# A two-layer convolution, attention and expert kernel: the first layer norm's output written by ScalarE instead of VectorE

## The chip, the cores and the metric

The kernel runs on all 8 cores of one Trainium2 chip. The metric is the device time, in microseconds (us), of the slowest core; lower is better. Each core has a TensorE (matrix products), a VectorE, a ScalarE, a GpSimd and a SyncE, which here only issues transfers. The engines run their own instruction lists in order and wait for one another through semaphores. In the profile they are called PE (PEld for its weight loads), DVE, ACT, POOL and SP.

## What is computed

Layer 0 takes an image `x` of shape 4 x 64 x 64 x 128: two 3 x 3 convolutions with a gate give `c3`, causal attention over the 4096 pixels of an image gives `mh`, and `x + c3 + mh` goes on. Layer 1 treats the pixels as tokens `t`:

```python
    t = _to_tokens(x)
    t = t + _L1_attn_ref(_ln_t(t))
    t = t + _L1_ffn_ref(_ln_t(t), ...)

    def _ln_t(v, eps=1e-5):
        m = jnp.mean(v, axis=-1, keepdims=True)
        s = jnp.var(v, axis=-1, keepdims=True)
        return (v - m) / jnp.sqrt(s + eps)

    def _L1_attn_ref(x):
        scores = jnp.einsum('btd,bsd->bts', x, x)
        return jnp.einsum('bts,bsd->btd', scores, x)
```

`_L1_ffn_ref` routes the tokens of each image to 64 small experts (a top 8 of the gate for each expert) and adds their outputs back. The change touches only the first `_ln_t`. The attention of layer 1 has no softmax, so with `z = _ln_t(t)` it equals `z (z^T z)`: the kernel needs the 128 x 128 matrix `G = z^T z` and the transposed `z`.

## The kernel before

Two cores share an image; each holds all 4096 tokens and 128 channels through layer 0, in 8 **groups** of 512 tokens (`GROUPS`, `GT`), a group being 4 **tiles** of 128 tokens (`NT`). A program called `PLAN` (lines 136 to 260) writes one list of steps; every engine walks through the same list and issues its own part of each step, so the place of a step in `PLAN` is its place in every engine's queue. `attention_steps` puts the steps of earlier and later groups beside the units of score work `("exp", g, u)` of the current group `g`, by the shares in `PLACES`; the convolution's steps are spread between them.

In a unit TensorE forms 512 columns of scores (L791, `qm` and `kst`), ScalarE takes their exponential (L1126, `ex`), and TensorE multiplies them with the values (L818, `vs`) in batches of four units, two units behind. Beside this, TensorE forms the scores of the next group once more (L769) for the row maxima that VectorE takes (L1345, `mpart`). When those are complete, VectorE, TensorE and ScalarE fold the maximum into `qm` of the next group (L1354, L1360, the fold on L843, L1366, L1116, L1376), without which `exp` of the next group can't start. Five PSUM banks are handed round (`ring_bank`): a bank is written again when the engine named in `read_of` has read its last content.

Once a group's attention is ready (`mix`, L1402, writes the tokens `T`), its first layer norm follows in three steps, `stats`, `z` and `gram`, which stand some 60%, 75% and 87.5% through the units of the next group. `stats(g)`: VectorE takes mean and variance (L1410, L1415), GpSimd the power -1/2 (L1680, L1683) into `rs[:, g % 2, 1, :]`. `z(g)` (L1434): VectorE waits for that power and for the transposes of the group before, and writes the four tiles of `zr` (L1421), with a signal `z_out` after the last. `gram(g)`: TensorE waits for `z_out`, forms `z^T z` (L851) and transposes the tiles (L843); VectorE adds the product to `G` (L1449), ScalarE copies the transposes to `zt` (L1141). For the last group all three stand at the very end, behind `copy(7)` and `mix(7)`, with 20 idle products on TensorE (`stay_warm`, L680) to bridge the wait.

The second stage begins when `G`, `zt` and `T` of group 7 are done (lines 877 to 879): `lin` (L888) multiplies `zt` with `G`, VectorE adds and takes the second layer norm, ScalarE (L1156) and GpSimd (L1714) write it, in the same form as in the change; the gate, the experts and the output follow. Expert weights come by SyncE's transfers, which wait for buffers (lines 634 to 655).

Of the kernel before, what the change touches and what calls it, by code (L numbers as in the profile page):

```python
# [28 lines left out]
ALU = mybir.AluOpType  # L29
ACT = mybir.ActivationFunctionType  # L30
# [6 lines left out]
GROUPS = 8  # L37
# [8 lines left out]
NT = GT // 128  # L46
# [216 lines left out]
def program(nc, x_cm, x_nat, w1, w2, wqkv, columns, w3, b3, gate_wt,  # L263
# [20 lines left out]
    def sb(name, shape, dt=F32, c=None):  # L284
        return (c or attctx).enter_context(nc.sbuf_tensor(name, shape, dt))

    def semaphore(name):
        return ctx.enter_context(nc.semaphore(name))

    def signal(name, unit=1):  # L290
        return Signal(semaphore(name), unit)

    with ctx:
# [23 lines left out]
        zt = sb("zt", [128, TOK], c=keep)  # L317
        T = sb("T", [128, TOK // 128, C], c=keep)
# [5 lines left out]
        mv = sb("mv", [128, LS, NT, 2], c=keep)  # L324
        rs = sb("rs", [128, LS, 4, NT], c=keep)
        zr = sb("zr", [128, NT, C], c=keep)
# [129 lines left out]
        mmm = signal("misc_products")  # L456
# [14 lines left out]
        t_half = signal("t_first_half")  # L471
        t_out, ct_out = signal("t_out"), signal("x_plus_c3")
        st1, mv1, ve1, rs1 = (signal(n) for n in ("ln1_stats", "ln1_mean_var", "ln1_var_eps", "ln1_rstd"))
        z_out, gram_out, zt_out = (signal(n) for n in ("z_out", "gram_out", "z_transposed"))

        cmm_index = {k: n for n, k in enumerate(conv_order)}
        midx = {k: n for n, k in enumerate(misc_order)}
# [31 lines left out]
        def ring(key):  # L509

            return ps[:, bank_of[key], :]
# [504 lines left out]
        def _(act):  # L1016
# [112 lines left out]
            def copy(g):  # L1129
# [5 lines left out]
                    act.wait_ge(mmm.sem, mmm.at(k))  # L1135
                act.activation(asb[:, :], pvbank, ACT.Copy).then_inc(a_out.sem, 1)

            def turned(g):

                act.wait_ge(mmm.sem, mmm.at(midx[("zt", g)]))  # L1140
                act.activation(zt[:, GT * g:GT * g + GT], ring(("zt", g)), ACT.Copy).then_inc(zt_out.sem, 1)  # L1141
# [1 line left out]
            stages = {"w1_sums": w1_sums, "w2": w2_own, "w2_sums": w2_sums, "small": small, "ready": ready,  # L1143
                      "exp_x": exp_x, "high_x": high_x, "copy_m": copy_m, "high_c": high_c, "tanh": tanh, "qkv": qkv,
                      "foldhigh": foldhigh, "exp": exponentials,
                      "copy": copy, "gram": turned}
            for st in PLAN:
                if st[0] in stages:
                    stages[st[0]](*st[1:])
# [53 lines left out]
        def _(dve):  # L1203
# [211 lines left out]
                    ins = dve.bn_aggr(mv[:, g % 2, r, :], stat[:, r, :])  # L1415
                ins.then_inc(mean.sem, 1)

            def normalised(g, out_tiles, out_sig):

                for r in range(NT):  # L1420
                    ins = dve.tensor_scalar(out_tiles[r], T[:, NT * g + r, :], mv[:, g % 2, r, 0:1],  # L1421
                                            rs[:, g % 2, 1, r:r + 1], ALU.subtract, ALU.mult)
                ins.then_inc(out_sig.sem, 1)

            def stats(g):

                dve.wait_ge(t_out.sem, t_out.at(g))
                if g:
                    dve.wait_ge(mv1.sem, mv1.at(g - 1))
                if g >= 2:  # L1430
                    dve.wait_ge(z_out.sem, z_out.at(g - 2))
                statistics(g, st1, mv1)

            def z(g):  # L1434

                dve.wait_ge(rs1.sem, rs1.at(g))
                k = midx[("zt", (g - 1) % GROUPS)]
                if g:
                    dve.wait_ge(mmm.sem, mmm.at(k))
                normalised(g, [zr[:, r, :] for r in range(NT)], z_out)  # L1440

            def gram(g):

# [96 lines left out]
            for h, before in enumerate((ALU.is_gt, ALU.is_ge)):  # L1540
                rows = slice(E * h, E * h + E)
                ins = dve.tensor_tensor(cmp[rows, :, :], other[rows, :].unsqueeze(1).broadcast_to([E, 8, 8]),
                                        own[rows, :].unsqueeze(2).broadcast_to([E, 8, 8]), before)
# [19 lines left out]
            for k in range(PAIRS):  # L1563
                here = slice(GT * k, GT * k + GT)
                dve.scalar_tensor_tensor(out=p[:, here], in0=left[:, here], scalar=GONE / 2, in1=probs[:, here],
                                         op0=ALU.is_lt, op1=ALU.mult).then_inc(p_out, 1)
# [49 lines left out]
            for h in range(2):  # L1616
                rows = slice(E * h, E * h + E)
                dve.scalar_tensor_tensor(out=oo[rows, h, :], in0=ps[rows, 4, 0:CH], scalar=sums[rows, 3:4],
                                         in1=fbr[rows, :], op0=ALU.mult, op1=ALU.add).then_inc(oo_out, 1)
# [186 lines left out]
```

## Time and profile before

| what | us |
| --- | --- |
| median of 3 runs | 405.58 (404.66 to 406.05) |
| the profiled execution, its own time | 406.82 |
| its span on the slowest core, core 3 (first to last instruction) | 404.8 |
| spans of the 8 cores | 401.1 to 404.8 |
| busy on core 3: PE / DVE / ACT / POOL | 356.8 / 269.7 / 177.9 / 131.5 |

The profiled execution took 1.24 us more than the median, and 2.0 us of its time lie outside the span. Times in the trace are us from the span's start on core 3. In a timeline a row gives start, duration, engine, line, tiles written and read, how many equal instructions it merges, and in brackets how long the engine had been idle and what ended that. In the chain of waits each piece is followed back from the end of the program to what released it. Matmuls overlap, so TensorE's busy time is not its time at full rate.

### The profile page before, as it was taken

The page shows a single profiled execution, that of the slowest core. Times are in us where ns is not written, and L with a number is a line of the kernel's source. Part 1 is how long each engine was busy: PE and PEld are TensorE (multiplying, and loading weights), DVE is VectorE, ACT ScalarE, POOL GpSimd, SP SyncE. Part 2 cuts the span into 40 slices and gives each one's busy share as a digit, 9 for nine tenths or more (in the row PEclk, how much of TensorE's full clock was granted, in tenths as well). Part 3 has the DMA queues.
Part 4 walks back from the last instruction along what each step waited for, and adds up shares of the span by engine and source line. Part 5 has one row for each costly group of instructions (what it writes and reads, how often), then busy time and mean ns, then how long its engine had stood idle before and what let it go on. Part 6 is the DMA issues. An engine that isn't in the chain of part 4 may idle for free. (4 is left out here: it accounts for less than half of the span.)

```text
span 404.8 us, 6470 instructions; the slowest of 8 cores (401.1 to 404.8 us)
## 1 busy us (share of the span) xinstructions
PE 356.8 (88%) x2398; PEld 260.2 (64%) x2398; DVE 269.7 (67%) x608; ACT 177.9 (44%) x305; POOL 131.5 (32%) x147
## 2 busy tenths in 40 slices
PE   4656798899999999899999979989988868999986
PEld 2456788788988887786775755644634655385225
DVE  4999956584956957857958868979731367482023
ACT  2433416355425344444446536556577216931001
POOL 0464486777863343240230220200210026500000
PEclk9768799999999999999999999999999996999999
DMA  7710111100000000001000009709700091539952
GB/s 167 187 47 2 33 34 32 50 2 2 0 2 2 27 2 26 2 0 28 1 2 26 2 0 309 238 0 300 245 2 0 17 285 48 208 109 319 316 193 104
DMA packets 8031, 34.09 MB, mean 84 GB/s; under 512 B 1344, under 2 KB 1984, under 8 KB 4800
## 3 DMA queue, kind: packets, MB, share of 16 engines
q1 hardware_dynamic: 8000, 33.68, 26.7%
q8 instruction: 19, 0.31, 0.3%
q14 instruction: 12, 0.10, 0.1%
HBM read 32.62 MB, written 1.05 MB: 83 GB/s over the span
## 5 line engine op out<-in xcount | busy, mean ns | idle before, releaser
L1126 ACT ACTIVATE ex<-ps 128x512 f32<-128x512 f32 (+1 forms) x136 | 75.0, 586 | 63.4 <-PE ps L791 47.5
L695 PE MATMUL ps<-cp,w2s 128*128 128x256 f32 (+2 forms) x624 | 94.3, 288 | 4.5 <-issue 2.5
L1345 DVE TENSOR_REDUCE mpart<-ps 128x1 f32<-128x512 f32 (+2 forms) x144 | 86.1, 637 | 17.3 <-PE ps L769 16.8
L695 PEld LDWEIGHTS ps<-cp,w2s 128*128 128x128 f32 x624 | 85.3, 193 | 11.4 <-issue 6.0
L791 PE MATMUL ps<-qm,kst 128*128 128x512 f32 (+2 forms) x144 | 53.4, 400 | 3.7 <-DVE qm L1376 2.9
L769 PE MATMUL ps<-kst,qst 128*128 128x512 f32 (+2 forms) x144 | 56.3, 407 | 0.4 <-ACT ex L1126 0.3
L695 PE MATMUL ps<-xp,w1s 128*128 128x256 f32 (+1 forms) x252 | 40.7, 316 | 8.7 <-DVE xp L1281 7.1
L695 PEld LDWEIGHTS ps<-xp,w1s 128*128 128x128 f32 x252 | 36.7, 213 | 13.9 <-issue 7.9
L818 PE MATMUL ps<-ex,vs 128*17 128x512 f32 (+2 forms) x288 | 38.4, 562 | 3.5 <-ACT ex L1126 3.5
L791 PEld LDWEIGHTS ps<-qm,kst 128*128 128x128 f32 x144 | 26.4, 188 | 17.4 <-ACT ex L1126 8.5
L769 PEld LDWEIGHTS ps<-kst,qst 128*128 128x128 f32 x144 | 26.7, 189 | 16.1 <-ACT ex L1126 6.4
L1655 POOL TENSOR_TENSOR p<-p 128x256 f32<-128x256 f32 x24 | 21.3, 889 | 36.9 <-ACT p L1078 36.9
L1680 POOL TENSOR_SCALAR rs<-mv 128x4 f32<-128x4 f32 x8 | 1.8, 228 | 96.3 <-issue 86.4
L1078 ACT ACTIVATE p<-ps 128x512 f32<-128x512 f32 x24 | 14.3, 595 | 33.4 <-PE ps L695 29.2
L1667 POOL TENSOR_TENSOR c<-p 128x512 f32<-128x512 f32 x8 | 12.2, 1526 | 26.8 <-DVE p L1303 26.8
L1656 POOL TENSOR_TENSOR p<-p 128x256 f32<-128x256 f32 x24 | 19.4, 806 | 0.0
L1303 DVE SCALAR_TENSOR_TENSOR p<-ps,cols,p 128x512 f32<-128x512 f32 x16 | 11.9, 747 | 9.6 <-POOL p L1656 7.4
L408 POOL TENSOR_TENSOR z2t<-T 128x512 f32<-128x512 f32 x7 | 8.1, 1156 | 27.8 <-DVE T L1298 19.9
L1156 ACT ACTIVATE z<-T,rs 128x128 f32<-128x128 f32 x28 | 11.6, 485 | 7.2 <-DVE rs L1505 7.2
L818 PEld LDWEIGHTS ps<-ex,vs 128*17 128x17 f32 x288 | 5.0, 95 | 12.9 <-ACT ex L1126 7.6
L1281 DVE TENSOR_TENSOR xp<-zt,xp 128x1280 fp32r<-128x1280 f32 (+1 forms) x7 | 11.0, 1574 | 3.1 <-ACT xp L1069 3.1
L1384 DVE TENSOR_TENSOR xn<-ps,xn 128x512 f32<-128x512 f32 x8 | 5.5, 684 | 11.0 <-PE ps L843 11.0
(201 smaller groups left out, 602.3 us busy)
## 6 DMA issues: line engine op xcount, KB each, us to landing
wa<-in_f SPq DMA_DIRECT2D x15, 1024.0 KB, 12.0
late<-in_f SPq DMA_DIRECT2D x3, 1024.0 KB, 9.1
xn<-in_x_nat SPq DMA_DIRECT2D x8, 256.0 KB, 3.2
zt<-in_f SPq DMA_DIRECT2D x2, 1024.0 KB, 7.7
T<-in_f SPq DMA_DIRECT2D x2, 1024.0 KB, 8.3
xi<-in_x_cm SPq DMA_DIRECT2D x6, 320.0 KB, 3.0
T<-in_w SPq DMA_DIRECT2D x1, 1152.0 KB, 10.6
left<-in_f SPq DMA_DIRECT2D x1, 1024.0 KB, 8.7
```

The source lines that it names most:

```text
L695: mm = pe.matmul(acc[:, a, dst, :], w[:, wi, dy, form, lo:lo + C], x[:, xi_, src, form, :], start=(m == wi == xi_ == 0), stop=(m >= HALF - ...
L769: mm = pe.matmul(bank[:, 0:w], qst[:, g % 2, 128 * r:128 * r + 128], kst[:, GT * c:GT * c + w], start=True, stop=(c < g))
L791: mm = pe.matmul(bank[:, at:at + w], kst[:, 128 * i:128 * i + 128], qm[:, g % 2, q0:GT], start=True, stop=not diag)
L818: mm = pe.matmul(pvbank[QUAD * q:QUAD * q + VW, q0:GT], vs[:, i, :], e[:, at:at + w], start=(i < 4 and not (g == 0 and i > 0)), stop=(i >= ...
L1078: act.activation(mc, conv_bank((k, g, "sum")), ACT.Copy).then_inc(m_copied.sem, 1)
L1126: act.activation(ex[:, n % ESL, 0:w], ring(("exp", g, u))[:, 0:w], ACT.Exp).then_inc(e_out.sem, 1)
L1156: ins = act.activation(z2[:, 128 * tile:128 * tile + 128], T[:, tile, :], ACT.Identity, bias=rs[:, n % LS, 2, r:r + 1], scale=rs[:, n % LS ...
L1303: ins = dve.scalar_tensor_tensor(out=(sg if k == "c2b" else ya).rearrange("p (n a) -> p a n", a=2), in0=own, scalar=cols[:, col:col + 1], ...
L1345: dve.tensor_reduce(mpart[:, g % 2, r, c:c + 1], ring(st)[:, 0:w], AX.X, ALU.max).then_inc(smax.sem, 1)
L1655: pool_e.tensor_tensor(ms[:, 0:GT // 2], mc[:, 0:GT // 2], mc[:, GT // 2:], ALU.add)
L1656: pool_e.tensor_tensor(ms[:, GT // 2:], mc[:, 0:GT // 2], mc[:, GT // 2:], ALU.subtract).then_inc(m_added.sem, 1)
L1667: pool_e.tensor_tensor(c3[:, GT * g:GT * g + GT], ya, sg, ALU.mult).then_inc(c3_out.sem, 1)
```

## The change

GpSimd's power is as before. VectorE's step `z(g)` shrinks to one instruction of four elements a row, which writes minus mean times power into `rs[:, g % 2, 2, :]` and signals `sh1`. ScalarE gets a step `z(g)`, at the same place in the list, which waits for `sh1` and for the transposes of the group before, and writes the four tiles as power times token plus that shift. `z_out` is now signalled by ScalarE.

```diff
--- before.py
+++ after.py
@@ -471,6 +471,7 @@
         t_half = signal("t_first_half")
         t_out, ct_out = signal("t_out"), signal("x_plus_c3")
         st1, mv1, ve1, rs1 = (signal(n) for n in ("ln1_stats", "ln1_mean_var", "ln1_var_eps", "ln1_rstd"))
+        sh1 = signal("ln1_shift")
         z_out, gram_out, zt_out = (signal(n) for n in ("z_out", "gram_out", "z_transposed"))
 
         cmm_index = {k: n for n, k in enumerate(conv_order)}
@@ -1135,6 +1136,16 @@
                     act.wait_ge(mmm.sem, mmm.at(k))
                 act.activation(asb[:, :], pvbank, ACT.Copy).then_inc(a_out.sem, 1)
 
+            def z(g):
+
+                act.wait_ge(sh1.sem, sh1.at(g))
+                if g:
+                    act.wait_ge(mmm.sem, mmm.at(midx[("zt", g - 1)]))
+                for r in range(NT):
+                    ins = act.activation(zr[:, r, :], T[:, NT * g + r, :], ACT.Identity, bias=rs[:, g % 2, 2, r:r + 1],
+                                         scale=rs[:, g % 2, 1, r:r + 1])
+                ins.then_inc(z_out.sem, 1)
+
             def turned(g):
 
                 act.wait_ge(mmm.sem, mmm.at(midx[("zt", g)]))
@@ -1143,7 +1154,7 @@
             stages = {"w1_sums": w1_sums, "w2": w2_own, "w2_sums": w2_sums, "small": small, "ready": ready,
                       "exp_x": exp_x, "high_x": high_x, "copy_m": copy_m, "high_c": high_c, "tanh": tanh, "qkv": qkv,
                       "foldhigh": foldhigh, "exp": exponentials,
-                      "copy": copy, "gram": turned}
+                      "copy": copy, "z": z, "gram": turned}
             for st in PLAN:
                 if st[0] in stages:
                     stages[st[0]](*st[1:])
@@ -1415,13 +1426,6 @@
                     ins = dve.bn_aggr(mv[:, g % 2, r, :], stat[:, r, :])
                 ins.then_inc(mean.sem, 1)
 
-            def normalised(g, out_tiles, out_sig):
-
-                for r in range(NT):
-                    ins = dve.tensor_scalar(out_tiles[r], T[:, NT * g + r, :], mv[:, g % 2, r, 0:1],
-                                            rs[:, g % 2, 1, r:r + 1], ALU.subtract, ALU.mult)
-                ins.then_inc(out_sig.sem, 1)
-
             def stats(g):
 
                 dve.wait_ge(t_out.sem, t_out.at(g))
@@ -1434,10 +1438,8 @@
             def z(g):
 
                 dve.wait_ge(rs1.sem, rs1.at(g))
-                k = midx[("zt", (g - 1) % GROUPS)]
-                if g:
-                    dve.wait_ge(mmm.sem, mmm.at(k))
-                normalised(g, [zr[:, r, :] for r in range(NT)], z_out)
+                dve.scalar_tensor_tensor(out=rs[:, g % 2, 2, :], in0=mv[:, g % 2, :, 0], scalar=-1.0,
+                                         in1=rs[:, g % 2, 1, :], op0=ALU.mult, op1=ALU.mult).then_inc(sh1.sem, 1)
 
             def gram(g):
```

The order of instructions shows the same places on each engine. On ScalarE, around `z(3)` (in the units of group 4; `ex` are the exponentials, `zt` the copy of `gram(3)`, `p` the convolution's and `fh` the fold's), before:

```order
L1126 ACTIVATE ex<-ps 128x512 x9
L1089 ACTIVATE p<-p 128x512
L1126 ACTIVATE ex<-ps 128x512 x5
L1141 ACTIVATE zt<-ps 128x512
L1078 ACTIVATE p<-ps 128x512
L1126 ACTIVATE ex<-ps 128x512
L1126 ACTIVATE ex<-ps 128x256
L1116 ACTIVATE fh<-qv 128x512
L1126 ACTIVATE ex<-ps 128x512 x2
```

and now (line numbers below the change are higher):

```order
L1127 ACTIVATE ex<-ps 128x512 x9
L1090 ACTIVATE p<-p 128x512
L1127 ACTIVATE ex<-ps 128x512 x3
L1145 ACTIVATE zr<-T,rs 128x128 x4
L1127 ACTIVATE ex<-ps 128x512 x2
L1152 ACTIVATE zt<-ps 128x512
L1079 ACTIVATE p<-ps 128x512
L1127 ACTIVATE ex<-ps 128x512
L1127 ACTIVATE ex<-ps 128x256
L1117 ACTIVATE fh<-qv 128x512
L1127 ACTIVATE ex<-ps 128x512 x2
```

The four `zr` instructions stand three exponentials into the former run of five, behind a wait for VectorE; two exponentials and `zt` follow them. On ScalarE at the end of the first stage, around `z(7)`, before:

```order
L1126 ACTIVATE ex<-ps 128x512 x26
L1141 ACTIVATE zt<-ps 128x512
L1126 ACTIVATE ex<-ps 128x512 x2
L1126 ACTIVATE ex<-ps 128x256
L1136 ACTIVATE asb<-ps 128x512
L1141 ACTIVATE zt<-ps 128x512
L1156 ACTIVATE z<-T,rs 128x128 x7
```

and now:

```order
L1127 ACTIVATE ex<-ps 128x512 x22
L1145 ACTIVATE zr<-T,rs 128x128 x4
L1127 ACTIVATE ex<-ps 128x512 x4
L1152 ACTIVATE zt<-ps 128x512
L1127 ACTIVATE ex<-ps 128x512 x2
L1127 ACTIVATE ex<-ps 128x256
L1137 ACTIVATE asb<-ps 128x512
L1145 ACTIVATE zr<-T,rs 128x128 x4
L1152 ACTIVATE zt<-ps 128x512
L1167 ACTIVATE z<-T,rs 128x128 x7
```

`z(6)` stands among the last exponentials of group 7, with four units and three diagonal ones behind it, and `z(7)` between the copy of the last attention (`asb`) and `zt`, where ScalarE had nothing. On VectorE around `z(3)` (`xn` is the step `ct`, `mpart` the maxima, `G` the sum of `gram`), before:

```order
L1345 TENSOR_REDUCE mpart<-ps 128x1 x2
L1384 TENSOR_TENSOR xn<-ps,xn 128x512
L1345 TENSOR_REDUCE mpart<-ps 128x1
L1421 TENSOR_SCALAR zr<-T,mv,rs 128x128 x4
L1345 TENSOR_REDUCE mpart<-ps 128x1 x2
L1449 TENSOR_TENSOR G<-ps,G 128x128
L1354 TENSOR_REDUCE nm<-mpart 128x4
L1360 COPY dg<-nm 128x4x2
L1345 TENSOR_REDUCE mpart<-ps 128x1 x2
L1366 TENSOR_TENSOR qv<-ps,qv 128x512
```

and now:

```order
L1356 TENSOR_REDUCE mpart<-ps 128x1 x2
L1395 TENSOR_TENSOR xn<-ps,xn 128x512
L1356 TENSOR_REDUCE mpart<-ps 128x1
L1441 SCALAR_TENSOR_TENSOR rs<-mv,rs 128x4
L1356 TENSOR_REDUCE mpart<-ps 128x1 x2
L1451 TENSOR_TENSOR G<-ps,G 128x128
L1365 TENSOR_REDUCE nm<-mpart 128x4
L1371 COPY dg<-nm 128x4x2
L1356 TENSOR_REDUCE mpart<-ps 128x1 x2
L1377 TENSOR_TENSOR qv<-ps,qv 128x512
```

One small instruction stands where the four tiles stood; nothing else moves on VectorE. On TensorE, GpSimd and SyncE no instruction is added, removed or moved.

## Rows read from the trace of the kernel before

**Rows 1.** The page: busy time (share of the span) and instructions of each engine.

```profile
PE 356.8 (88%) x2398; PEld 260.2 (64%) x2398; DVE 269.7 (67%) x608; ACT 177.9 (44%) x305; POOL 131.5 (32%) x147
```

**Rows 2.** Waits of TensorE, whole span: who for whom, us, times, longest.

```profile
PE ps L791 <- DVE qm L1376: 2.9, 3, 1.1
...
PE ps L851 <- DVE zr L1421: 2.3, 2, 1.3
```

**Rows 3.** Chain of waits from group 7's first layer norm on: start, us, piece.

```profile
325.48 1.16 PE ps L851 x8
...
327.81 1.14 PE ps L888 x8
...
374.75 16.50 DMA wa<-in_f
```

**Rows 4.** Chain of waits, second layer norm on ScalarE.

```profile
335.49 0.17 DVE rs L1505
335.69 1.66 ACT z L1156 x4
337.39 1.12 PE ps L902 x4
```

**Rows 5.** Timeline, VectorE's tiles and TensorE's gram of groups 0 and 2.

```profile
139.76 1.54 DVE L1421 TENSOR_SCALAR zr<-T,mv,rs 128x128 f32<-128x128 f32 x4
...
142.31 1.10 PE L851 MATMUL ps<-zr 128*128 128x128 f32 x8
...
198.35 1.11 DVE L1421 TENSOR_SCALAR zr<-T,mv,rs 128x128 f32<-128x128 f32 x4
...
202.12 1.05 PE L851 MATMUL ps<-zr 128*128 128x128 f32 x8
```

**Rows 6.** Timeline, the same of group 1.

```profile
168.22 2.03 DVE L1421 TENSOR_SCALAR zr<-T,mv,rs 128x128 f32<-128x128 f32 x4
...
170.31 1.16 PE L851 MATMUL ps<-zr 128*128 128x128 f32 x8 [1.07 <-DVE zr L1421]
```

**Rows 7.** Timeline, the same of group 3, with ScalarE's exponential before it.

```profile
227.50 0.60 ACT L1126 ACTIVATE ex<-ps 128x512 f32<-128x512 f32 x1 [1.80 <-PE ps L791]
...
227.88 1.10 DVE L1421 TENSOR_SCALAR zr<-T,mv,rs 128x128 f32<-128x128 f32 x4
...
229.04 1.16 PE L851 MATMUL ps<-zr 128*128 128x128 f32 x8
```

**Rows 8.** Timeline, the same of groups 4 and 5, with two rows on a bank.

```profile
259.12 1.11 DVE L1421 TENSOR_SCALAR zr<-T,mv,rs 128x128 f32<-128x128 f32 x4
...
260.92 1.11 PE L851 MATMUL ps<-zr 128*128 128x128 f32 x8
...
287.07 0.60 ACT L1126 ACTIVATE ex<-ps 128x512 f32<-128x512 f32 x1 [0.27 <-PE ps L791]
287.24 1.11 DVE L1421 TENSOR_SCALAR zr<-T,mv,rs 128x128 f32<-128x128 f32 x4
...
288.86 1.05 PE L851 MATMUL ps<-zr 128*128 128x128 f32 x8
...
290.55 0.48 PE L791 MATMUL ps<-qm,kst 128*128 128x512 f32 x1
```

**Rows 9.** Timeline, the same of group 6.

```profile
310.94 1.11 DVE L1421 TENSOR_SCALAR zr<-T,mv,rs 128x128 f32<-128x128 f32 x4
...
312.70 1.05 PE L851 MATMUL ps<-zr 128*128 128x128 f32 x8
```

**Rows 10.** Timeline, VectorE's tiles of group 7, at the end of the first stage.

```profile
324.31 1.12 DVE L1421 TENSOR_SCALAR zr<-T,mv,rs 128x128 f32<-128x128 f32 x4 [1.55 <-POOL rs L1683]
```

**Rows 11.** Timeline, VectorE's `qm` of group 4, behind `z(2)`.

```profile
206.16 0.75 DVE L1376 SCALAR_TENSOR_TENSOR qm<-fh,con,qv 128x512 fp32r<-128x512 f32 x1 [0.78 <-ACT fh L1116]
```

**Rows 12.** Timeline, TensorE behind a wait; a window's busy times, TensorE's clock third from last.

```profile
334.70 0.66 PE L902 MATMUL ps<-con,z 128*128 128x128 f32 x4 [2.18 <-ACT z L1156]
...
337.00:345.00 8.00, 7.61 (x31) 4.70 (x32) 5.17 (x31) 5.86 (x14) 5.62 (x9) 0.68 0.01 2
```

## The prediction, made before the changed kernel had run

> **What bounds the kernel now.** I read the page first: TensorE is busy for 88% of the span, VectorE for 67%, ScalarE for 44% [rows 1]. That invites the view that VectorE's work is worth moving to ScalarE. But the share is an average, so I went on to the waits of TensorE, the engine that the others feed. What the reader is to see there: TensorE waited for the output of this layer norm (L851 behind `zr`) at two places only, 2.3 us in all, and for `qm`, the result of VectorE's maxima and the fold behind them, at three, 2.9 us [rows 2]. These 5.2 us are what a quicker VectorE could give back around the steps that the change touches. Then I followed the chain of waits from group 7's layer norm on: the gram product at 325.48, the first product of the second stage at 327.81 and, much later, 16.50 us of expert weights are on it one after the other [rows 3]. Those weights are requested when buffers come free, behind TensorE's products, so a delay at 325.48 is a delay of the end. Last I read the timeline around each of the eight places of `z(g)`, which gives the terms of the sum.
>
> **The price of one group.** The change removes 4 tile instructions from VectorE, 1.10 to 1.12 us together where nothing disturbs them [rows 7 to 10]. It adds one instruction of four elements to VectorE, a hop to ScalarE, and four tiles there. The trace has just these three in the second layer norm, in the same forms: VectorE's shift starts at 335.49, ScalarE's first tile at 335.69, its four tiles take 1.66, and TensorE starts 0.04 after their end, at 337.39 [rows 4]. So from the start of VectorE's step to TensorE's gram it takes 0.20 + 1.66 + 0.04 = 1.90 us, against 325.48 - 324.31 = 1.17 before [rows 3, 10]. The four tiles are thus later by 0.73 us wherever TensorE waits for them. VectorE's place stays, so its step starts when it did; ScalarE must be free as well.
>
> What of the 0.73 reaches the end depends on how long the tiles lay ready before TensorE took them. New gram start = VectorE's start + 1.90, if that is later than the old one:
>
> - Group 0: 139.76 + 1.90 = 141.66, TensorE comes at 142.31 [rows 5]: nothing. Group 2: 200.25, TensorE comes at 202.12 [rows 5]: nothing. What hides it is TensorE's score and convolution work ahead of `gram`; with that gone, each would cost up to 0.73.
> - Group 1: VectorE's tiles took 2.03 there and TensorE waited 1.07 for them [rows 6]. Now 168.22 + 1.90 = 170.12 against 170.31: **-0.19**.
> - Group 3: VectorE's start gives 229.78; ScalarE's exponential before it ends at 227.50 + 0.60 = 228.10, and 1.70 more is 229.80, against 229.04 [rows 7]: **+0.76**. The tiles had been ready only just in time.
> - Group 4: 261.02 against 260.92 [rows 8]: **+0.10**. Group 5: 289.14 against 288.86 [rows 8]: **+0.28**. Group 6: 312.84 against 312.70 [rows 9]: **+0.14**. In these I take ScalarE as free when the shift arrives; an exponential in the way adds at most its 0.60.
> - Group 7: nothing hides it. 326.21 against 325.48 [rows 3, 10]: **+0.73**.
>
> **What queues behind the new wait.** On ScalarE the exponentials behind `zr` start after it. The worst case is group 5: an exponential that started at 287.07 can't start before 287.24 + 0.20 + 1.66 = 289.10, two us later. Who needs it? Its PSUM bank is written again by the scores at 290.55 [rows 8], and 289.10 + 0.60 = 289.70 is in time; the batch of products that reads it comes later still. At the convolution's copy behind `z(0)` and `z(1)` the convolution's bank is next wanted half a pass later, by the order of the program. I cost these at nothing; the cover is TensorE's lead of two or three units over ScalarE, and if it is gone each place pays up to 1.66.
>
> **VectorE's relief** is 1.11 - 0.17 = 0.94 us in each of the seven groups with work behind, 6.6 us at most. I credit nothing but group 1's 0.19. The row for this is `qm` behind `z(2)`: VectorE sat idle for 0.78 us before it, waiting for ScalarE's `fh` [rows 11]. A lead of 0.94 us that VectorE gains at `z` is lost at the next such wait. SyncE, GpSimd and TensorE issue what they did, in the order they did; the transfers shift only with what they wait for.
>
> **Sum:** -0.19 + 0.76 + 0.10 + 0.28 + 0.14 + 0.73 = **+1.82 us**. The profiled execution took 406.82, 1.24 more than the median; on its own base that is 408.64, and on the median, 405.58 + 1.82 = **407.4 us**, 0.45% slower.
>
> **Bounds of the unknown.** The tiles on ScalarE in the first stage, with VectorE and TensorE busy beside them, are not in the trace. Least: a TensorE wait that grows only in group 7, +0.73. Most: they stretch as VectorE's did in group 1, to 2.03 [rows 6]; 2.03 - 1.66 = 0.37 in six places, +2.2 on the sum. I take 1.66, since rows 4 are the same instruction beside a busy VectorE.
>
> **A rule against the change.** The row says that the four tiles take 1.66 on ScalarE and 1.11 on VectorE [rows 4, 8]. The Trainium skill (ScalarE: Activation LUTs, Rules for kernel authors) has additions and multiplications done on VectorE, not on ScalarE, as the latter is slower for each element. By that rule alone all eight places would pay; by the rows, five do, and two of those in full.
>
> **The rivals.**
>
> *Every place pays.* ScalarE is on the path everywhere, since exponentials queue behind the wait and TensorE's lead is used up: 8 x 0.73 = 5.8, **411.4 us**. For it: exponentials do queue behind the wait, by 2 us in group 5. Against it: groups 0, 2 and the bank of group 5 have 0.65, 1.87 and 0.85 us to spare [rows 5, 8].
>
> *Absorbed.* The stalls of groups 3 to 6 are made up by a wait behind them that ends with something else, and only group 7 pays: **406.3 us**. For it: 2.9 us of waits for `qm` stand behind them [rows 2]. Against it: `qm` comes by way of the fold, which TensorE transposes after `gram`, so that wait moves along.
>
> *Faster: VectorE's relief counts.* `qm` needs the last maximum, and the maxima stand behind `z` on VectorE. If it is VectorE's queue that `qm` waits for, its relief of 0.94 moves the start of three groups ahead, 2.8 of the 2.9 us [rows 2]; with group 7's 0.73 that is 405.58 - 2.8 + 0.73 = **403.5 us**. It decides if the maxima end later than ScalarE's `fh`. For it: VectorE is half as busy again as ScalarE [rows 1]. Against it: rows 11. The Trainium skill (Perfetto Trace Analysis, Identifying the Most-Contended Engine) points this way too: take the engine with the highest occupancy first. Here TensorE is that engine, and VectorE only second.
>
> *The clock.* Before the gram of group 7 TensorE would wait 1.3 [rows 2] + 0.73 = 2.0 us. In the second stage a wait of 2.18 us stands before a stretch with a granted clock of 0.68, a mixture of 2.4 and 1.2 GHz [rows 12]. If the same follows here, the products of 1.16 and 1.14 us [rows 3] take twice as long: 407.4 + 2.3 = **409.7 us**. Against it: behind today's wait of 1.3 us the gram takes 1.16, hardly more than the 1.05 of groups 5 and 6 [rows 3, 8, 9].
>
> **Chances.** The sum 0.50, absorbed 0.20, faster 0.13, the clock 0.11, every place 0.06. The range of 405.4 to 409.8 leaves out the rival that is faster and the one where every place pays, 0.19 together; its lower end lies 0.9 under the absorbed case, its upper end holds the clock and the stretched tiles (409.6). A change under about 0.3%, 1.2 us, can't be told from none. Slower than that (over 406.8) are the sum but for 0.05 of its chance, the clock and every place: 0.62. The same: 0.20 + 0.05 = 0.25. Faster: 0.13.
>
> **What would show it.** Right: 32 instructions on ScalarE write `zr`, four in about 1.66 us; TensorE's waits before L851 are some 0.9 us in group 1, 0.8 in group 3, 0.3 in group 5 and 2.0 in group 7, all for ScalarE; `qm` is waited for as long as before; VectorE is busy for some 9 to 10 us less, ScalarE for 14 to 16 more, with nothing gained from the first. Wrong: shorter waits for `qm`; a gram that waits in group 0 or 2; longer waits for exponentials in the units behind `z`; a half clock after 326.

## The result, and the profile after

The changed kernel took 408.56 us (median of 4 runs, 407.95 to 409.04); the kernel before, run beside it, 405.36. The ratio is **1.0062, 95% interval [1.0042, 1.0083]**: 2.5 us slower (405.36 x 0.0062; 1.7 to 3.4). The two medians lie 3.2 us apart, inside that interval. 407.4 had been forecast, from a sum of +1.82.

The page of the changed kernel (slowest core: 4, span 407.2 us): busy time, share of the span and instructions of each engine.

```profile
PE 355.9 (87%) x2398; PEld 259.7 (64%) x2398; DVE 261.4 (64%) x584; ACT 189.4 (47%) x337; POOL 131.7 (32%) x147
```

Against [rows 1] VectorE is busy for 8.3 us less and ScalarE for 11.5 more. The change did what it says, and an engine at 67% was relieved. The waits of TensorE (for whom, at which line: us in all, times, longest) tell what that was worth:

```profile
PE ps L852 <- ACT zr L1145: 4.1, 3, 2.4
...
PE ps L819 <- ACT ex L1127: 3.5, 8, 0.6
...
PE ps L792 <- DVE qm L1387: 2.9, 3, 1.1
...
PE ps L844 <- DVE mpart L1356: 1.2, 3, 0.6
```

Lines from 474 on have moved by one to eleven: L852 is the gram that was L851, L792 the scores that were L791. The wait for the norm's tiles is 4.1 us where it was 2.3 [rows 2]; the wait for `qm` is 2.9 us at three places, as it was. Where the 4.1 come from, in the timeline (start, us, engine, line, operation, idle before and what ended it) of groups 3 and 5:

```profile
227.98 0.15 DVE L1441 SCALAR_TENSOR_TENSOR rs<-mv,rs 128x4 f32<-128x4 f32 x1
228.17 1.65 ACT L1145 ACTIVATE zr<-T,rs 128x128 f32<-128x128 f32 x4
...
229.87 1.16 PE L852 MATMUL ps<-zr 128*128 128x128 f32 x8 [0.83 <-ACT zr L1145]
...
288.60 1.65 ACT L1145 ACTIVATE zr<-T,rs 128x128 f32<-128x128 f32 x4 [0.62 <-DVE rs L1441]
...
290.30 1.16 PE L852 MATMUL ps<-zr 128*128 128x128 f32 x8
```

From VectorE's shift to the gram it takes 229.87 - 227.98 = 1.89 us; 1.90 was forecast. The gram of group 5 takes 1.16 where it took 1.05 [rows 8]: TensorE now begins it in the moment in which the tiles arrive, where before it had them lying ready. In the kernel before its first weight load started at 288.63, 0.23 us ahead of its first product and beside the product in front of it; now load and product both start at 290.30. The end of the first stage:

```profile
323.14 0.87 DVE L1421 BATCH_NORM_STATS2 stat<-T 128x6 f32<-128x128 f32 x4
...
324.53 0.38 DVE L1426 BATCH_NORM_AGGREGATE mv<-stat 128x2 f32<-128x6 f32 x4 [0.51 <-DVE stat L1421]
...
326.46 0.17 DVE L1441 SCALAR_TENSOR_TENSOR rs<-mv,rs 128x4 f32<-128x4 f32 x1 [1.55 <-POOL rs L1685]
326.66 1.65 ACT L1145 ACTIVATE zr<-T,rs 128x128 f32<-128x128 f32 x4 [6.35 <-DVE rs L1441]
...
328.36 1.37 PE L852 MATMUL ps<-zr 128*128 128x128 f32 x8 [2.37 <-ACT zr L1145]
...
331.32 6.93 PE L889 MATMUL ps<-G,zt 128*128 128x128 f32 x40 [0.73 <-issue]
```

Two things stand here that no term of the sum had. VectorE idles for 0.51 us between the statistics and their aggregates, on the path to the gram (in the kernel before it is 0.14). And the 40 products of L889 take 6.93 us; the same 40 took 4.70 before, so TensorE ran part of them at its lower level. Windows of that stretch (length, busy times of PE, PEld, DVE, ACT and POOL, then the mean granted clock, DMA share, GB/s) show 0.82 and 0.69 from 326 to 339, a mixture of 1.2 and 2.4 GHz, and the full clock behind:

```profile
326.00:331.00 5.00, 2.23 (x12) 1.82 (x12) 0.46 (x2) 2.02 (x5) 0.43 (x1) 0.82 0.68 202
331.00:339.00 8.00, 6.93 (x40) 6.77 (x40) 5.29 (x25) 1.20 (x4) 2.34 (x5) 0.69 0.83 293
339.00:342.00 3.00, 1.55 (x12) 1.36 (x12) 2.66 (x15) 1.96 (x6) 2.25 (x3) 1.00 0.01 3
```

The waits alone don't add up to the loss, so the trace was also cut at the first gram product of each group, on all eight cores. Between those marks the cores agree within 0.1 us with few exceptions; below are medians over them, in us, of this kernel and of all that were run after it (there is no E7). "Sum" is the change of gram 0 to gram 7 against the kernel before, "measured" the ratio less 1, times the median of the kernel before beside which the kernel ran, with its interval. Executions in which one die ran longer at a lower granted clock are left out of the ratios (429.57 of E8 is such a one), and in the last session (E10 to E13) TensorE was granted less clock in the second stage on most cores of most executions and the kernel before itself took 413.79 us, so these four stand beside that number alone.

| kernel | gram 0 to 6 | gram 6 to 7 | sum | measured |
|---|---|---|---|---|
| before | 170.36 | 12.79 | | |
| the change | 171.77 | 13.99 | +2.61 | +2.5 (1.7 to 3.4) |
| E1 | 171.80 | 13.26 | +1.91 | +2.2 (1.2 to 3.0) |
| E2 | 170.39 | 13.52 | +0.76 | +0.8 (-0.4 to 1.9) |
| E3 | 171.82 | 13.99 | +2.66 | +2.8 (1.7 to 3.7) |
| E4 | 169.83 | 12.81 | -0.51, last gram +0.39 | +0.2 (-0.8 to 1.1) |
| E5 | 169.35 | 12.11 | -1.69 | **-1.7 (-2.4 to -1.0)** |
| E6 | 176.08 | 12.30 | +5.23 | one run, 413.01 on 406.48 |
| E8 | 169.68 | 12.88 | -0.59 | 405.78 and 429.57 on 406.48 |
| E9 | 171.82 | 13.61 | +2.28 | one run, 409.50 on 406.48 |
| E10 | 171.58 | 13.61 | +2.04 | one run, 414.05 on 413.79 |
| E11 | 169.02 | 12.11 | -2.02 | -1.4 (-2.5 to -0.2) |
| E12 | 169.50 | 12.79 | -0.86 | one run, 414.27 on 413.79 |
| E13 | 169.65 | 12.45 | -1.05, last gram +0.39 | +0.8 (-0.1 to 1.7) |

What the reader is to see: for the change and for E1 to E5, whatever happens behind gram 7, the measured time moves, within its interval, by what gram 7 moved. A delay of TensorE in the first stage reaches the end nearly one for one.

### The profile page after: what moved, and what is told of

Its sections match the earlier page's. It is cut to its first block and busy times, and to the rows that moved or that the text cites. A ratio compares the mean times of both kernels' runs of the same rounds, so it can differ in the third digit from the quotient of the medians.

```text
span 407.2 us, 6478 instructions; the slowest of 8 cores (402.4 to 407.2 us)
## 1 busy us (share of the span) xinstructions
PE 355.9 (87%) x2398; PEld 259.7 (64%) x2398; DVE 261.4 (64%) x584; ACT 189.4 (47%) x337; POOL 131.7 (32%) x147
## 3 DMA queue, kind: packets, MB, share of 16 engines
HBM read 32.62 MB, written 1.05 MB: 83 GB/s over the span
## 5 line engine op out<-in xcount | busy, mean ns | idle before, releaser
L1127 ACT ACTIVATE ex<-ps 128x512 f32<-128x512 f32 (+1 forms) x136 | 74.4, 585 | 56.8 <-PE ps L792 44.4
L792 PE MATMUL ps<-qm,kst 128*128 128x512 f32 (+2 forms) x144 | 53.5, 400 | 3.7 <-DVE qm L1387 2.9
L696 PE MATMUL ps<-xp,w1s 128*128 128x256 f32 (+1 forms) x252 | 39.4, 308 | 7.5 <-DVE xp L1292 6.0
L696 PEld LDWEIGHTS ps<-xp,w1s 128*128 128x128 f32 x252 | 35.5, 205 | 12.6 <-issue 6.9
L792 PEld LDWEIGHTS ps<-qm,kst 128*128 128x128 f32 x144 | 26.4, 188 | 17.4 <-ACT ex L1127 7.6
L1145 ACT ACTIVATE zr<-T,rs 128x128 f32<-128x128 f32 x32 | 13.2, 482 | 10.6 <-DVE rs L1441 10.5
```

Of the source, the lines that this page charges most:

```text
L696: mm = pe.matmul(acc[:, a, dst, :], w[:, wi, dy, form, lo:lo + C], x[:, xi_, src, form, :], start=(m == wi == xi_ == 0), stop=(m >= HALF - ...
L792: mm = pe.matmul(bank[:, at:at + w], kst[:, 128 * i:128 * i + 128], qm[:, g % 2, q0:GT], start=True, stop=not diag)
L1127: act.activation(ex[:, n % ESL, 0:w], ring(("exp", g, u))[:, 0:w], ACT.Exp).then_inc(e_out.sem, 1)
L1145: ins = act.activation(zr[:, r, :], T[:, NT * g + r, :], ACT.Identity, bias=rs[:, g % 2, 2, r:r + 1], scale=rs[:, g % 2, 1, r:r + 1])
```

## The experiments

**E1 and E2: the last group apart from the other seven.** E1 is the changed kernel with group 7's tiles back on VectorE, E2 the kernel before with group 7's alone on ScalarE. The edit of E1, in ScalarE's `z` and in VectorE's (in E2 the condition is `g < GROUPS - 1`):

```diff
+                if g == GROUPS - 1:
+                    return
...
+                if g == GROUPS - 1:
+                    for r in range(NT):
+                        ins = dve.tensor_scalar(zr[:, r, :], T[:, NT * g + r, :], mv[:, g % 2, r, 0:1],
+                                                rs[:, g % 2, 1, r:r + 1], ALU.subtract, ALU.mult)
+                    ins.then_inc(z_out.sem, 1)
+                    return
```

Expected of E1: 

> The first layer norm's output of group 7 goes back to VectorE; groups 0 to 6 stay on ScalarE. My theory: the change costs in two places, TensorE's waits for the tiles in groups 3 to 6 (some 1.4 us from the gram of group 0 to that of group 6) and the end of the first stage (a wait that is 1.1 us longer before the gram of group 7, and a fall of TensorE's granted clock behind it, up to 1.8 us). So here the 1.4 us stay, the wait before the last gram is 1.3 us again, the first products of the second stage run at the full clock, and the time is about 406.8, 1.4 above the kernel before. Rival, that ScalarE's load among the exponentials is the whole cost and the end of the stage adds only 0.7: 407.8.

Expected of E2: 

> The mirror of the run before: groups 0 to 6 on VectorE as in the kernel before, only group 7 on ScalarE. My theory: from the gram of group 0 to that of group 6 nothing changes against the kernel before (within 0.1 us); the wait before the gram of group 7 is 2.0 to 2.4 us; the granted clock falls in the products behind it on most cores; the time is 0.8 to 2.9 above the kernel before, about 407.3. Rival, all cost among the exponentials: 406.1, 0.7 above.

E2 came out as expected: gram 6 to gram 7 is 13.52 - 12.79 = 0.73 longer, to the hundredth the price of one group, and the granted clock falls behind that gram on five of eight cores. In its timeline the aggregates follow without the longer gap:

```profile
321.08 0.87 DVE L1423 BATCH_NORM_STATS2 stat<-T 128x6 f32<-128x128 f32 x4
322.10 0.38 DVE L1428 BATCH_NORM_AGGREGATE mv<-stat 128x2 f32<-128x6 f32 x4
...
325.93 1.40 PE L852 MATMUL ps<-zr 128*128 128x128 f32 x8 [1.99 <-ACT zr L1147]
```

E1 lost more than was expected: +1.9 by its stretches where +1.4 had been named. In E1 ScalarE writes no tile in group 7, and yet the gap is there, and TensorE waits 1.64 instead of 1.27:

```profile
323.94 0.38 DVE L1428 BATCH_NORM_AGGREGATE mv<-stat 128x2 f32<-128x6 f32 x4 [0.51 <-DVE stat L1423]
...
327.05 1.16 PE L852 MATMUL ps<-zr 128*128 128x128 f32 x8 [1.64 <-DVE zr L1447]
```

So the gap of 0.51 is not the doing of ScalarE's tiles in group 7. 0.76 and 1.91 make 2.67, and the whole change has 2.61: the parts add, and nothing is made up between them.

**E3: the clock.** The changed kernel, in which TensorE computes more of the products without use that it has ahead of gram 7 (L681).

```diff
-WARM_START, WARM_Z, WARM, WARM_OUT = 4, 20, 15, 5
+WARM_START, WARM_Z, WARM, WARM_OUT = 4, 29, 15, 5
```

Expected: 

> The changed kernel with 29 in place of 20 idle products on TensorE before the gram of group 7, so that it is busy for most of the longer wait. My theory: if it is the wait that lets the clock fall, the fall between gram 7 and the second layer norm's transposes goes away, the stretch from gram 7 to them takes 9.2 us on every core as in the kernel before, and the time goes down by up to 1.8, to about 407. Rival, that the fall has nothing to do with that wait: 408.6 as the changed kernel.

TensorE's wait before gram 7 fell to 0.35, and the 40 products take 4.70 again, as on all eight cores:

```profile
325.94 1.16 PE L852 MATMUL ps<-zr 128*128 128x128 f32 x8 [0.35 <-ACT zr L1145]
...
328.27 4.70 PE L889 MATMUL ps<-G,zt 128*128 128x128 f32 x40 [0.73 <-issue]
...
340.79 2.08 PE L889 MATMUL ps<-G,zt 128*128 128x128 f32 x8
```

The first half of the expectation held and the second missed: the time is +2.8, no better than the change. The last row, from the slowest core, shows one reason: here eight products take 2.08 us, twelve us later. In this execution the granted clock fell 9 to 10 us behind gram 7 on six of eight cores, twice as long on cores 1 and 5 as on the others. Cores 4 and 5 also had a granted clock of 0.81 for parts of the time behind 364. These two do not explain all of it: from gram 7 to the end the median of the cores is 77.66, 0.7 less than in the change, and why the time shows nothing of that stays open.

**E4 and E5: the size of the signal.** In both the gram waits for one tile at a time and not for the fourth: E4 on the changed kernel, E5 on the kernel before (nothing on ScalarE).

```diff
-                pe.wait_ge(z_out.sem, z_out.at(g))
...
+                    pe.wait_ge(z_out.sem, NT * g + r + 1)
...
-                ins.then_inc(out_sig.sem, 1)
+                                      rs[:, g % 2, 1, r:r + 1], ALU.subtract, ALU.mult).then_inc(out_sig.sem, 1)
```

Expected of E4: 

> The changed kernel, with ScalarE signalling each tile and TensorE's gram products waiting tile by tile, not for all four. My theory, that what TensorE waits for is the end of the four tiles: the gram starts 1.2 us earlier where it waits, its end comes some 0.8 us earlier, so the waits of groups 3 to 6 vanish (the stretch from gram 0 to gram 6 is within 0.3 of the kernel before) and the one before gram 7 shrinks to 1.2; the clock stays up; the time is about 405.8. Rival, that late exponentials and not the tiles cost the time: the stretch stays 1.4 longer and the time is over 407.

Expected of E5: 

> The kernel before, with VectorE's four tiles of the first layer norm each counted on the semaphore, so that TensorE's gram waits tile by tile and not for the fourth. Nothing is moved to ScalarE. Theory (the price of the change is lateness of tiles where TensorE waits, and a wait that is shortened is given back to the end): in group 7 the gram starts when one tile is there, about 1.11 x 3/4 = 0.8 us earlier (wait 1.27 -> about 0.45), in group 1, where the four tiles took 2.03 us, up to 1.0 earlier; gram of group 0 to gram of group 6 some 0.8 shorter than the 170.36 of before, gram 6 to gram 7 about 12.0 instead of 12.79; the time 1.2 to 1.8 us under the kernel before. Rival (waits behind make it up, or the half clock comes at another place): the time within 0.6 us of the kernel before, although the waits before the gram are gone.

E4 takes back the loss and no more; its interval holds no change. The stretch to gram 6 came out 0.53 under the kernel before, where within 0.3 of it had been expected. TensorE's wait before gram 7 is 1.1 us shorter than in the change, but the gram then runs at the pace of ScalarE's tiles, 1.55 instead of 1.16:

```profile
325.51 1.65 ACT L1146 ACTIVATE zr<-T,rs 128x128 f32<-128x128 f32 x4 [6.32 <-DVE rs L1441]
326.15 1.55 PE L853 MATMUL ps<-zr 128*128 128x128 f32 x8 [1.28 <-ACT zr L1146]
```

E5 beats the kernel before: 0.9958 [0.9941, 0.9976], and by its stretches -1.69, within the 1.2 to 1.8 expected. VectorE's tiles are no hindrance to the gram's pace at the end:

```profile
322.27 1.12 DVE L1422 TENSOR_SCALAR zr<-T,mv,rs 128x128 f32<-128x128 f32 x4 [1.55 <-POOL rs L1683]
322.77 1.17 PE L852 MATMUL ps<-zr 128*128 128x128 f32 x8 [0.59 <-DVE zr L1422]
```

**E6: a later gram.** The changed kernel with `"gram": 0.95` for 0.875 in `PLACES`.

Expected: 

> The changed kernel with TensorE's gram placed later in each group (at 0.95 of the group's units instead of 0.875), so that the tiles lie ready when it comes; ScalarE's copy behind the gram moves later with it. Theory (TensorE pays because the tiles come 0.73 us late at grams that had no slack): the waits before the grams of groups 3 to 6 vanish, and gram 0 to gram 6 is 170.4 plus or minus 0.3 instead of 171.77. Rival (ScalarE's occupation delays exponentials and copies, wherever the gram stands): gram 0 to gram 6 stays at 171.5 to 172, and the waits for exponentials grow.

This was a miss, and a badly chosen mark as well, since gram 6 itself moves; gram 0 to gram 7 is the fair stretch, and it is 2.6 longer than in the change. TensorE's waits of E6 show that the lateness of the tiles went as expected (one wait before the gram is left, group 7's), and that others took its place: exponentials 4.9 for 3.5, `qm` 3.5 for 2.9.

```profile
PE ps L819 <- ACT ex L1127: 4.9, 9, 1.1
...
PE ps L792 <- DVE qm L1387: 3.5, 4, 1.3
...
PE ps L852 <- ACT zr L1145: 2.3, 1, 2.3
```

The waits for exponentials grew, as the rival has it. What in the later place of the gram, its copy and its transposes causes the new waits was not separated. The run does not tell ScalarE's occupation from TensorE's wait; E8 does.

**E8: ScalarE's occupation alone.** The kernel before, in which ScalarE writes the same four tiles of groups 0 to 6 too, to a spare buffer `zd` that nobody reads (VectorE computes the shift for it first).

```diff
+                act.wait_ge(sh1.sem, sh1.at(g))
+                for r in range(NT):
+                    ins = act.activation(zd[:, r, :], T[:, NT * g + r, :], ACT.Identity, bias=rs[:, g % 2, 2, r:r + 1],
+                                         scale=rs[:, g % 2, 1, r:r + 1])
+                ins.then_inc(zd_out.sem, 1)
```

Expected: 

> The kernel before, VectorE still writes the tiles that TensorE reads, and ScalarE writes the same four tiles of groups 0 to 6 as well, to a spare tile that nobody reads, at the place that the change gives it. This is the occupation of ScalarE alone, without TensorE's wait for it. Theory (occupation is hidden): gram 0 to gram 6 is 170.4 to 170.9 (VectorE's added shift of 0.15 us ahead of its tiles may show where TensorE waits). Rival (the exponentials that queue behind the tiles are what costs): gram 0 to gram 6 near the 171.77 of the change, and waits of TensorE for exponentials that are longer by about 1 us in all.

From gram 1 to gram 6 each interval is that of the kernel before within 0.07 us, and the wait for exponentials is 3.5, 8 times, as before: occupying ScalarE costs nothing here. But gram 0 to gram 1 fell from 27.91 to 27.15, and neither theory had a gain. The kernel before has, in group 1, beside VectorE's tiles (2.03 us for four [rows 6]):

```profile
168.50 0.73 POOL L1655 TENSOR_TENSOR p<-p 128x256 f32<-128x256 f32 x1 [2.34 <-ACT p L1078]
169.19 0.72 POOL L1656 TENSOR_TENSOR p<-p 128x256 f32<-128x256 f32 x1
```

and E8 the same additions later, since ScalarE's copy that feeds them queues behind the spare tiles:

```profile
169.19 1.11 DVE L1433 TENSOR_SCALAR zr<-T,mv,rs 128x128 f32<-128x128 f32 x4
169.30 1.65 ACT L1146 ACTIVATE zd<-T,rs 128x128 f32<-128x128 f32 x4 [1.07 <-DVE rs L1452]
170.35 1.16 PE L853 MATMUL ps<-zr 128*128 128x128 f32 x8 [0.21 <-DVE zr L1433]
171.51 0.74 POOL L1673 TENSOR_TENSOR p<-p 128x256 f32<-128x256 f32 x1 [4.45 <-ACT p L1080]
```

**E12 and E11: GpSimd beside VectorE.** E12 is the kernel before with this one pair of additions held until the tiles of group 1 are written, E11 is E5 with the same.

```diff
+                if n == 19:
+                    pool_e.wait_ge(z_out.sem, z_out.at(1))
                 pool_e.tensor_tensor(ms[:, 0:GT // 2], mc[:, 0:GT // 2], mc[:, GT // 2:], ALU.add)
```

Expected of E12: 

> The kernel before with nothing but that one pair of GpSimd's additions held until VectorE's four tiles of group 1 are written. Theory (GpSimd's addition beside them costs the tiles of group 1 0.8 us, and TensorE waits for them): the four tiles take 1.11 instead of 1.94, TensorE's wait before gram 1 falls from 0.97 to about 0.15, gram 0 to gram 1 from 27.91 to about 27.1, all else as before: gram 0 to gram 6 169.6 instead of 170.36. Rival (the tiles are long in group 1 whatever GpSimd does): 170.36.

Expected of E11: 

> The kernel before with VectorE's tiles signalled one by one (as in the experiment that was faster than the kernel before by 0.42%), and with one pair of GpSimd's additions held until VectorE's four tiles of group 1 are written. In the kernel before two of VectorE's four tiles of group 1 take 0.75 us each instead of 0.34, while GpSimd's addition of the convolution's halves runs beside them; in the kernel where ScalarE wrote spare tiles that addition came later, and all four took 0.34. Theory (the two engines slow one another down when they work at once): tiles of 0.34, the gram of group 1 back from 1.55 to about 1.16, gram 0 to gram 1 from 26.87 to 26.5, gram 0 to gram 6 about 169.0 to 169.3; time 0 to 0.5 us under that experiment, 1.6 to 2.4 under the kernel before. Rival (the additions are then late for the convolution, or the tiles are long for another reason): gram 0 to gram 6 at 169.4 or more.

E12 came out as expected: the tiles take 1.12, gram 0 to gram 1 is 27.08 instead of 27.91, and the other intervals are as before.

```profile
167.69 1.12 DVE L1421 TENSOR_SCALAR zr<-T,mv,rs 128x128 f32<-128x128 f32 x4
168.86 1.16 PE L851 MATMUL ps<-zr 128*128 128x128 f32 x8 [0.16 <-DVE zr L1421]
168.98 0.72 POOL L1657 TENSOR_TENSOR p<-p 128x256 f32<-128x256 f32 x1 [3.34 <-DVE zr L1421]
```

So GpSimd's additions cost the kernel before 0.83 us at this place; the one execution of E12, 414.27 on 413.79, does not show it in the time. Tile by tile, in the kernel before two take 0.34 us and the two beside the additions 0.75 to 0.76 each (0.84 and 0.76 on core 3, whose rows are shown), about as long as an addition. The Trainium skill (SBUF — State Buffer, Who interferes with whom) has VectorE and GpSimd share a pair of ports, which the one that comes first keeps for its whole instruction while the other waits, and names `tensor_scalar` among VectorE's operations that can take it. The trace agrees: on all eight cores each of the two long tiles ends within 0.1 us after the addition beside it.

E11's mark was wrong by one: the gain stands not in gram 0 to gram 1 (26.87, as in E5) but in the gram itself, 1.16 instead of E5's 1.54, and so in gram 1 to gram 2 (31.84 instead of 32.21). Gram 0 to gram 6 is 169.02, within the 169.0 to 169.3 expected. Its measured -1.4 (-2.5 to -0.2) is beside a kernel of 413.79 and does not separate it from E5.

**E9 and E10: VectorE's gap.** In the changed kernel, E9 adds 26 semaphore counts that nobody waits for to VectorE's list behind the statistics of group 6, E10 28 of them at its start.

```diff
+            for _ in range(28):
+                dve.sem_inc(s_held, 1)
```

Expected of E9: 

> The changed kernel with 26 semaphore counts that nobody waits for added to VectorE's list in group 6, behind the second statistics; no data and no wait changes. In the changed kernel a gap of 0.51 us instead of 0.14 stands before VectorE's aggregates of the statistics of group 7, on the path to the gram; such gaps stood in the kernel before at the aggregates of groups 2 and 6, where nobody waited for them. Theory (the gap belongs to a place in VectorE's list, where a block of its instructions ends and the next is loaded, and the change moved that place by removing three instructions in each group): the gap before the aggregates of group 7 falls to about 0.14, the wait before gram 7 from 2.37 to about 2.0, gram 6 to gram 7 from 13.99 to about 13.6. Rival (the gap belongs to the statistics of group 7 themselves, or to ScalarE working beside VectorE): it stays at 0.51 and the interval at 13.99.

Expected of E10: 

> The changed kernel with 28 semaphore counts that nobody waits for at the very start of VectorE's list; no data and no wait changes. In the traces VectorE shows an extra gap at fixed places of its own list, 128 instructions apart: in the changed kernel one of about 0.2 us behind the aggregates of group 4 (TensorE's transposes behind a maximum then wait 0.63 instead of 0.39) and one of 0.37 before the aggregates of group 7. 28 instructions earlier both places lie where VectorE has nothing to do. Theory (these two gaps are the part of the loss that the prediction did not have): gram 3 to gram 4 falls from 32.17 to about 31.95, the wait before gram 7 from 2.37 to 2.00, gram 6 to gram 7 from 13.99 to 13.61; gram 0 to gram 7 is 185.15 instead of 185.76. Rival (the wait behind the maximum of group 4 is not of that kind): gram 3 to gram 4 stays at 32.17.

Both intervals came out as expected. E9's aggregates follow without the longer gap (324.06) and TensorE waits 1.99. In E10 it waits 1.99 too, the wait before the transposes in group 4 is 0.38, where the changed kernel has 0.63, and gram 3 to gram 4 fell from 32.17 to 31.97. The rows are of E9, of the changed kernel and of E10:

```profile
324.06 0.38 DVE L1426 BATCH_NORM_AGGREGATE mv<-stat 128x2 f32<-128x6 f32 x4
...
327.88 1.16 PE L852 MATMUL ps<-zr 128*128 128x128 f32 x8 [1.99 <-ACT zr L1145]
```

```profile
257.97 0.66 PE L844 MATMUL ps<-con,c 128*128 128x128 f32 x4 [0.63 <-DVE mpart L1356]
```

```profile
256.74 0.66 PE L844 MATMUL ps<-con,c 128*128 128x128 f32 x4 [0.38 <-DVE mpart L1359]
...
326.76 1.16 PE L852 MATMUL ps<-zr 128*128 128x128 f32 x8 [1.99 <-ACT zr L1145]
```

The gap goes with a place in VectorE's list and not with the statistics of group 7. Counted from zero, semaphore instructions included, it stands at number 571 in the kernel before (there within the aggregates of group 6, where nobody waited), in the change (the first aggregate of group 7) and in E9 (one of the added counts). E10 did not work as its text says, though: at 571 VectorE had work, the last statistics of group 6, and these follow without a gap.

**E13: the change at its best.** E4 with the 28 counts of E10.

Expected: 

> The changed kernel with ScalarE's tiles signalled one by one and the 28 counts at the start of VectorE's list: the best form of ScalarE's tiles. Theory: without the two gaps gram 3 to gram 4 goes from 32.41 to about 32.2, gram 6 to gram 7 from 12.81 to 12.44, gram 0 to gram 6 169.6; by its stretches 1.1 us under the kernel before, the time 0 to 1.2 us under it, and still 0.5 us over VectorE's tiles signalled one by one. Rival (ScalarE's tiles are no worse than VectorE's once signalled): as fast as VectorE's, 1.7 us under the kernel before.

By its stretches it came out as expected: 169.65 and 12.45, 0.64 behind E5 (182.10 against 181.46 from gram 0 to gram 7) and with the last gram 0.39 longer. The measured time is +0.8 (-0.1 to 1.7) and not under the kernel before, where the stretches say -1.05 + 0.39 = -0.66. This difference of 1.5 us, with an interval of about 0.9 to either side, does not stand in the stretches up to gram 7; what made it is open.

## Why the prediction was right, and where a step of it missed

The price of a group, +0.73 where TensorE waits, was measured alone at 0.73 (E2). The places were right, and the terms of groups 4 and 7 were clearly too small (measured: the interval from gram to gram, change less before):

| group | 1 | 2 | 3 | 4 | 5 | 6 | 7 | sum |
|---|---|---|---|---|---|---|---|---|
| predicted | -0.19 | 0 | +0.76 | +0.10 | +0.28 | +0.14 | +0.73 | +1.82 |
| measured | -0.10 | -0.01 | +0.73 | +0.28 | +0.31 | +0.23 | +1.20 | +2.64 |

**The step that failed** is "VectorE's place stays, so its step starts when it did". It does not in group 7: the shift starts 0.37 late because a gap in VectorE's list, which in the kernel before stood where nobody waited, now stands ahead of the last aggregates, 0.37 of the 0.47 that this term missed (E9), and a like gap makes 0.20 of group 4's +0.28 (E10). Three instructions fewer in each group, and from group 1 on one wait fewer, moved what stands at those places; without the two gaps the change loses 2.04 (E10). The other miss is small: the grams of groups 4, 5 and 6, which now start as the tiles arrive, take 1.16 instead of 1.05 to 1.11, and each hands 0.05 to 0.11 on to the next interval. 0.37 + 0.20 + 0.05 + 0.11 + 0.11 = 0.84, where 0.82 lies between 1.82 and 2.64. The +0.09 of group 1 is made up by small differences the other way in the other groups: it comes from reading the sum on core 3, where VectorE's four tiles of group 1 took 2.03 us; on the other cores they took 1.94 to 1.95.

*Group 1* came near by two effects that the prediction did not tell apart: 0.83 gained by keeping VectorE's tiles out of GpSimd's way (E12), 0.73 paid. 27.81 of the change less 27.08 of E12 is this 0.73 once more. The upper bound of the range, ScalarE's tiles stretched as VectorE's were in group 1, rested on a contention that ScalarE is not part of: its four tiles took 1.64 to 1.66 in every group and on every core.

*VectorE's relief at nothing, late exponentials at nothing*: right. The waits for `qm` and for exponentials are unchanged to the tenth, and E8 occupied ScalarE without a cost. Of the signs named, three missed in size. ScalarE is busy for 11.5 us more, not 14 to 16: its line of tiles has 13.2, the line of exponentials fell from 75.0 to 74.4, and the rest was not followed up. VectorE is busy for 8.3 less, not 9 to 10. TensorE's wait in group 5 is 0.1, not 0.3, although the gram comes as late as forecast.

*The rivals.* Not every place pays: groups 0 and 2 wait for nothing. Nothing is absorbed: E1 and E2 add up. VectorE's relief brought nothing faster. The clock fell as that rival has it, but most of its price came back. In the execution profiled, 7 of 8 cores ran a stretch behind gram 7 at less than the full clock. From gram 7 to the second norm's first transposes it took 9.22 us on every core of the kernel before, and a median of 10.74 (up to 11.09) in the change. But the kernel before has a lower clock some 9 to 10 us behind gram 7, on 5 of 8 cores. On the three where it lasts longest it takes 19.8 to 20.0 us instead of 18.1 between those transposes and the next stage, and in the change it is 17.9 on all eight. From gram 7 to the end the median is 78.03 before and 78.37 after, +0.3 and not +2.3, and preventing the early fall brought nothing that the time shows (E3). What decides on which cores and where the clock falls is open.

*The rule against the change* (the Trainium skill, ScalarE: Activation LUTs, Rules for kernel authors) pointed the right way, though not all eight places paid. With a signal for each tile on either engine, ScalarE's tiles are still 0.6 us behind VectorE's (E13 and E5), and their gram 0.39 longer.

## What to carry to other kernels

A step moved to an idle engine is priced at its consumer: hop and tiles on the new engine against the old, at each place where the consumer has no slack; relief of the giving engine counts only where a wait of the bottleneck ends on that engine and that engine did not itself wait for another. Here TensorE's waits for `qm` end on VectorE and stayed at 2.9 us, as VectorE itself sat waiting for ScalarE's `fh`, at the place that [rows 11] shows. Before moving work, look at the grain of the signal: letting the gram start on one tile of four (E5) gave 1.7 us without moving any work, where the move lost 2.5. Cutting the trace at marks of the bottleneck engine, on all cores, resolves 0.1 us where the time of a run scatters by 1.

## What was not expected of the hardware

In VectorE's list an instruction can be 0.2 to 0.4 us late at numbers that lie 128 apart, on all eight cores. At 571 it is late in the kernel before, in the change and in E9; at 443 in the change and not in the kernel before; at 315 in the kernel before and not in the change; in E10 not at 571, but at 699. The number stays when instructions ahead are added or removed, and so another instruction comes to stand there. What decides whether a gap appears at such a number is not shown. On the page of the changed kernel one DMA queue, q14, moves "instruction", 12 packets for 0.10 MB, some 8 KB each; that these transfers are the cause is inferred, not shown. The Trainium skill (Runtime: NRT & Kernel Launch, Instruction fetch mechanics) has the crossing from one block of instructions to the next mostly hidden; here, if it is that, 0.37 us of it lay on the path, and the measurement decides.
